# Down stage of a fused attention and FFN layer: residual loads, output stores and the last hidden loads are tied to the count of finished down-projection groups

## The diff under test

After it, the load of residual tile `m` of the first half waits until 6m + 1 groups of pass 0 are finished; the output store of tile `m` of the first half waits until 6m + 1 groups of pass 4 (the first pass of the second half) are finished; and the last four hidden loads of the first half, which stood ahead of the fourth weight load in SyncE's queue, are issued one each behind the weight loads of steps 3 to 6. The wait for all up-stage matmuls that stood ahead of them is gone, since the weight load of step 3 waits for a later event. The stores of the second half are as they were.

```diff
@@ ScalarE, after the normalization of tile m
                     row = tb * 1024 + m * 128
+                    if q == 0:
+                        a.wait_ge(dn_mm, MM_AT[p + 1] + 6 * m + 1)
                     a.dma_start(out=d_out[row:row + 128, :], in_=z[m][:]).then_inc(st_out[m], 16)
@@ GpSimd
             for m in range(8):
+                g.wait_ge(dn_mm, 6 * m + 1)
                 g.dma_start(out=z[m][:], in_=d_y1[m * 128:(m + 1) * 128, :]).then_inc(l_z[m], 16)
@@ SyncE
-            q.wait_ge(up3_mm, 256)
-            for k in range(12, 16):
-                hidden_stored(q, k)
-                hidden_load(0, k)
             for s in range(3, 8 * NPASS):
                 q.wait_ge(dn_mm, FREE_MM[s - 2])
                 w2_load(s)
+                if s < 7:
+                    hidden_stored(q, s + 9)
+                    hidden_load(0, s + 9)
```

## What the kernel has to compute

```python
def reference(x, Ws, Wa, Wo, bo, W1, W2, W3):      # x: 4 x 4096 x 2048
    state, action = x @ Ws, x @ Wa                 # rank 256
    w = softmax(causal(state @ action.T / 16))
    x = layernorm(x + (w @ x) @ Wo.T + bo)
    hidden = silu(x @ W1.T) * (x @ W3.T)           # 8192 wide
    hidden = fwht(hidden)                          # Walsh-Hadamard, normalized
    return layernorm(x + hidden @ W2.T)
```

## Baseline

| what | value |
|---|---|
| median of 3 executions | 3525.39 us (3522.77 to 3665.96) |
| profiled execution's own time | 3527.58 us |
| its span, slowest core | 3526.0 us |
| spans of the 8 cores | 3509.0 to 3526.0 us |
| PE busy | 3409.1 us (97%) |
| DVE busy | 1410.9 us (40%) |
| down-stage matmuls (L422) | 891.6 us busy, 4096 of them |
| idle of PE before them, until a DMA of `w2h` | 37.1 us, 3 times |
| HBM traffic over the span | 146 GB/s |

### One profiled run, no edit

One profiled execution on the slowest core, in us unless ns is written; L12 is line 12 of the kernel. 1 busy time (PEld: TensorE's weight loads), 2 busy tenths in 40 slices (PEclk: granted clock), 3 DMA queues, 4 the chain that ended last, 5 costly groups with the idle time before them and its releaser, 6 DMA issues.

```text
span 3526.0 us, 42096 instructions; the slowest of 8 cores (3509.0 to 3526.0 us)
## 1 busy us (share of the span) xinstructions
PE 3409.1 (97%) x17184; PEld 1603.2 (45%) x17184; DVE 1410.9 (40%) x1341; ACT 517.0 (15%) x779; POOL 113.2 (3%) x217
## 2 busy tenths in 40 slices
PE   6989999999999999999999999999989999889997
PEld 5654444444444444444444444444434444334443
DVE  2233235535777677767777776110101101210112
ACT  2332221111111111111111111100000000100001
POOL 2000000000000000000000000000000000000000
PEclk9999999999999999999999999999999999989999
DMA  9411246433444544455545553472252225842235
GB/s 159 83 43 43 55 120 199 164 127 78 126 126 126 126 126 126 126 127 129 132 129 132 131 131 99 93 206 55 47 185 79 77 72 174 281 137 77 72 120 179
DMA packets 158508, 424.46 MB, mean 120 GB/s; under 512 B 8432, under 2 KB 82288, under 8 KB 141680
## 3 DMA queue, kind: packets, MB, share of 16 engines
q1 hardware_dynamic: 125456, 276.97, 23.6%
q0 software_dynamic: 30560, 128.01, 19.8%
q10 hardware_dynamic: 2304, 16.78, 1.4%
HBM read 407.12 MB, written 109.05 MB: 146 GB/s over the span
## 4 chain that ended last, share of the span: by engine, by line
PE 93%; DMA 3%; ACT 1%; DVE 1%; issue 1%; another core or an unknown queue 1%; SPq 0%; POOL 0%; ACTq 0%; DVEq 0%; POOLq 0%
PE up L389 25%; PE up L398 25%; PE dps L422 24%; PE av L310 6%; PE av L326 3%; PE sc L326 3%; PE pja L260 2%; PE tps L371 2%; DMA w2h<-w2p 1%; PE tr L240 1%; PE sc L279 1%; DMA V<-xo 1%; PE pjs L263 1%; DVE Praw L472 0%
## 5 line engine op out<-in xcount | busy, mean ns | idle before, releaser
L422 PE MATMUL dps<-w2h,hgrp 128*128 128x512 bf16 x4096 | 891.6, 381 | 37.1 <-DMA w2h<-w2p 37.1
L389 PE MATMUL up<-y1t,w1b 128*128 128x512 bf16 x4096 | 925.8, 379 | 1.5 <-ACT y1t L695 1.5
L398 PE MATMUL up<-y1t,w3b 128*128 128x512 bf16 x4096 | 925.8, 379 | 0.0
L422 PEld LDWEIGHTS dps<-w2h,hgrp 128*128 128x128 bf16 x4096 | 402.3, 98 | 526.3 <-issue 47.8
L389 PEld LDWEIGHTS up<-y1t,w1b 128*128 128x128 bf16 x4096 | 400.7, 98 | 484.6 <-issue 1.8
L398 PEld LDWEIGHTS up<-y1t,w3b 128*128 128x128 bf16 x4096 | 400.8, 98 | 483.3
L595 DVE TENSOR_TENSOR hst<-silu,up 128x512 bf16<-128x512 bf16 x256 | 176.2, 688 | 799.5 <-PE up L398 796.6
L610 DVE TENSOR_TENSOR z<-dps,z 128x512 f32<-128x512 f32 x64 | 44.3, 691 | 816.7 <-PE dps L422 816.7
L736 ACT ACTIVATE silu<-up 128x512 bf16<-128x512 f32 x256 | 152.9, 597 | 1126.5 <-PE up L389 1126.5
L310 PE MATMUL av<-V,PT 128*128 128x512 bf16 x1088 | 243.7, 384 | 12.4 <-ACT ob L687 12.3
L581 DVE TENSOR_TENSOR ty<-tx 128x2048 f32<-128x2048 f32 x96 | 219.3, 2285 | 0.0
(11 more groups left out here) (81 smaller groups left out, 1298.5 us busy)
## 6 DMA issues: line engine op xcount, KB each, us to landing
w2h<-w2p SPq DMA_DIRECT2D x72, 1024.0 KB, 5.2
tx<-w2c SPq DMA_DIRECT2D x32, 2048.0 KB, 13.5
w1b<-w1tp POOLq DMA_DIRECT2D x64, 512.0 KB, 5.7
w3b<-w3tp POOLq DMA_DIRECT2D x64, 512.0 KB, 7.2
hid<-hst SPq DMA_DIRECT2D x64, 512.0 KB, 7.6
w2p<-tw SPq DMA_DIRECT2D x32, 1024.0 KB, 14.1
hgrp<-hid SPq DMA_DIRECT2D x32, 1024.0 KB, 12.0
V<-xo POOLq DMA_DIRECT2D x32, 512.0 KB, 60.4
```

The lines of the kernel that those rows point to most:

```text
L389: mm = t.matmul(up[n % 2][:], w1b[hc % 3][:, k * 128:(k + 1) * 128], y1t[:, k, n * 512:(n + 1) * 512], start=(k == 0), stop=(k == 15), ski ...
L398: mm = t.matmul(up[2 + n % 2][:], w3b[hc % 3][:, k * 128:(k + 1) * 128], y1t[:, k, n * 512:(n + 1) * 512], start=(k == 0), stop=(k == 15), ...
L422: mm = t.matmul(dps[m][:], hgrp[2 * qb + h2 // 4][:, h2 % 4, m * 128:(m + 1) * 128], w2h[s % 3][:, :, h2, :], start=(qb == 0 and h2 == 0), ...
```

## Forecast, written ahead of the run

TensorE was taken to bound the down stage, with three waits for weight tiles. Two waits (32.9 us) and low clock (3.0 and 2.4 us) made 38 us, less 3 kept back: 3525 - 35 = 3490 us, range 3480 to 3508.

## Measured

Change in run time: -0.95%.

The changed kernel takes 3489.94 us (median of 5 executions, 3487.14 to 3491.06), the kernel before, timed beside it, 3522.77 us: a ratio of 0.9905, with a 95% interval of 0.989 to 0.9921, or by that ratio about 33.5 us less (28 to 39). The profiled execution's span is 3488.4 us; the spans of the cores run from 3472.9 to 3488.4 us.

A forecast was written before the change was run, and what follows sets the result against it.

The forecast's parts named there:

- Three waits on weight tiles: Down stage: TensorE stands still for weight tiles 9.15, 23.76 and 4.24 us; the first two should go, 32.9 us.
- The low clock behind each wait: Down stage, after the first two waits: 128 and 43 matmuls cost 3.0 and 2.4 us more than at 0.217 us each.
- The third wait: Down stage: TensorE's 4.24 us stop for a weight tile, which the change was to leave untouched.
- remnants: Down stage: 3 us of the 38 us gain held back for what might be left over.
- The sum: Whole kernel: 38 us gained, 3 us kept back, so 3525 - 35 = 3490 us.
- Traffic of pass 4: Pass 4: one store and one load per 10.4 us, 202 GB/s, plus weights 75, estimated 277 GB/s, below the 336 reached.
- The way to the slower side: Passes 0 and 4: weights lose to spread stores and loads, a dozen steps stretch by some 4 us each, 3540 us.
- The last residual tile of the second half: Pass 4: comes after some 75 us of 111, with about 30 us for store and reload, so should arrive in time.
- Both parts spread the traffic of pass 0: Pass 0: the change spreads hidden and residual loads to about 250 GB/s for four steps, so the 9.15 us wait goes.

## Review

### Why the prediction was right

The main cause: in the kernel before, TensorE stood still for 9.15 us in pass 0 and for 23.76 us in pass 4, because one 1 MB weight tile took 30 and 51 us to land beside bulk transfers (the first of them went out behind four hidden loads, at 2599.54 us and not at 2592.7, one step after the start of the stage); with the bulk spread over the passes no weight load takes over 20.5 us, less than the 28 us by which it is issued ahead there, and both waits are gone. Pacing the output stores alone, and with them the reloads, removed the wait of pass 4 and took 25.7 us off (19 to 32); moving the four hidden loads behind the weight loads alone removed the wait of pass 0 and gave executions of 3512.37 and 3514.87 us against 3521 to 3528. Both together, without the pacing of the first residual loads, took 3485.92 to 3490.07 us, the whole change 3487.14 to 3491.06.

1. *Three waits on weight tiles bound the stage beside the matmuls, and two of them go: 32.9 us.* Right. Idle time of TensorE before the down-stage matmuls fell from 37.1 to 6.0 us, 31.1 us.
2. *The low clock behind each wait costs 5.4 us more.* Right. The down-stage matmuls' busy time fell from 891.6 to 886.0 us, 5.6 us; in pass 4, where the granted clock was 0.63 in the stretch of the long wait (between the levels of 1.2 and 2.4 GHz), it is now 1.00, the higher level, with TensorE busy throughout.
3. *The third wait is untouched, and 3 us are kept back for remnants.* Nearly: it was 4.24 us on the slowest core before and is 5.99 us on the slowest after, so about 2 us came back there. It lies in the last two passes, where a weight load is issued only 14 us ahead and took 17.8 us before and 19.6 us after, beside the stores that the change does not pace. Why it grew was not tested; the slowest core is another one, and there the wait had been 2.07 us.
4. *The sum.* The stage is 36.8 us shorter on the slowest core (31.1 + 5.6), where the prediction had 38 less 3; the time fell by 33.5 us (28 to 39). The 3 us kept back were read from no row. The predicted 3490 us and the measured 3489.94 us agree more closely than either number is certain, and that is luck; the two waits and the slow matmuls behind them are not.
5. *Traffic of pass 4 stays below what the DMA reached: an estimated 277 GB/s against 336.* Near: 293 GB/s from 3019 to 3102 us, the time of the eight stores and loads, with a peak of 309 GB/s while the DMA engines were 98% busy for the 32 us from 3026 us, where the first two stores and the last hidden loads fall together. For the four steps of pass 0 the estimate was 250 GB/s, and from 2591 to 2646 us it was 255. But the long wait of the kernel before and this peak, in which TensorE never waits, both show engines 98% busy: that the DMA is full does not by itself make a wait.
6. *What the prediction left out: how a full DMA is shared.* In 15 us of the jam the weight queue, the store queue and the residual queue moved 312, 311 and 312 packets, with 1.03 KB in a weight packet and 7.3 KB in each of the others, so the weights got 0.32 of 4.89 MB, 21 GB/s, and needed 75. The Trainium skill, "DMA: Bandwidth & Descriptors", section "Queues, rings and completion order", says that each DMA engine takes the queues that have work in turn, one packet at a time; the three counts agree. Whether its packet is the unit that the profile counts, no run here shows. That it is this sharing and not the number of bytes was shown by a kernel that held nothing back and only split the residual loads and the stores into four, with packets of about 1.8 KB for the stores and 3.3 KB for the loads: the weights' share of the bytes rose from 7% to 19% at engines as full as before, and the wait of pass 4 fell from 23.76 to 1.49 and 1.36 us.
7. *The way to the slower side, weights that lose each contest with spread stores and loads, 3540 us.* It did not come: with one store and one load at a time both bulk queues are empty between transfers (from 3039 to 3042 us they moved 15 packets together and the weights 534), and from 3033 to 3054 us the weights moved 1.57 MB, 75 GB/s, just what a step needs.
8. *The last residual tile of the second half comes in time.* Right: its load went out 82 us after the start of pass 4 (3019.3 to 3101.51 us), and it landed 7.6 us later, 90 us after that start; the tile is needed at about 111 us.
9. *Both parts spread the traffic of pass 0.* Only one was needed. The first wait took 4 MB of hidden loads ahead of the weight tile in the same queue and 8 MB of residual loads beside it; with either out of the way it is gone in the profiled execution. By time the two may differ: with the hidden loads moved alone the kernel took 3512.37 and 3514.87 us, with the residual loads paced alone 3512.0 to 3527.32 us, only 6 us less than before by its ratio; why that is less than the 9 us of the wait stays open. The whole change without the pacing of the residual loads took 0.9895 of the time before, with it 0.9905.

Of pass 4, pacing the reloads alone, with the stores let go at once, left a wait of 14.11 us; but four of the eight reloads still ran ahead of that wait, so how it divides between stores and reloads is not shown.

### What to carry to other kernels

A short wait of TensorE on a prefetched tile that lands fast everywhere else is the sign of a jam: look up what else the DMA queues carry there, in packets as well as in bytes, since here the stream of 1 KB packets got 7% of the bytes of a full DMA. Where the bulk has slack, as the residual tiles and stores had here, tie each bulk transfer to the consumer's progress, and put the urgent load ahead of the bulk in its own queue. Removing one of two overlapping causes was enough in pass 0, so try the parts singly before keeping them all.

### What was not expected of the hardware

While each had work, the queues shared the full DMA by count of packets almost exactly: 312, 311 and 312 in one stretch of the kernel before, 459 and 460 in another. And the same bytes in smaller pieces helped at one place and hurt at another: with residual tiles moved in four pieces the wait of pass 4 fell from 23.76 to 2.85 us on the slowest core, and that of pass 0 rose from 9.15 to 18.18 us.
